# Attention passes of a graph network: who makes the one-hots of the last eleven groups

**Trace summary.** How to read it: one execution, slowest core, us unless ns; L and a number is a source line. 1 busy time by engine, 2 the same in 40 slices (tenths; PEclk the granted TensorE clock), 3 DMA queues, 4 the chain that set the end, 5 groups by cost and what they waited for, 6 DMA issues and landing times. The chain is left out here.

```text
span 6001.2 us, 111484 instructions
## 1 busy us (share of the span) xinstructions
PE 4177.3 (70%) x22034; PEld 3497.3 (58%) x22035; DVE 4335.3 (72%) x10830; ACT 2693.3 (45%) x6544; POOL 3716.4 (62%) x3882
## 2 busy tenths in 40 slices
PE   2577777747988985676676567777675677777649
PEld 2466666646764554666666556666664566666634
DVE  5888888877774137777777687777777777777764
ACT  0455555536542002545455535555554345454551
POOL 2777777744540007777777477777774777777730
PEclk7899999888999996667677666666666666666769
DMA  3577777753554743333333233333331333333317
GB/s 83 164 207 217 211 218 208 218 146 116 149 161 122 273 155 96 89 86 89 86 89 87 52 85 92 85 91 89 86 89 45 86 81 82 81 82 81 86 38 261
DMA packets 491373, 729.33 MB, mean 122 GB/s; under 512 B 79995, under 2 KB 309969, under 8 KB 491022
## 3 DMA queue, kind: packets, MB, share of 16 engines
q0 software_dynamic: 123968, 282.81, 19.5%
q1 hardware_dynamic: 239888, 354.30, 19.0%
q10 hardware_dynamic: 127166, 88.94, 4.8%
HBM read 601.60 MB, written 124.16 MB: 121 GB/s over the span
## 5 line engine op out<-in xcount | busy, mean ns | idle before, releaser
L1759 POOL DMA_INDIRECT rows<-scratch_gat,index x2496 | 2519.4, 1009 | 1388.5 <-issue 739.5
L2082 PE MATMUL sums<-xr,hot_t 128*128 x5016 | 1034.7, 373 | 268.0 <-DVE z L2002 228.6
L2082 PEld LDWEIGHTS sums<-xr,hot_t 128*128 128x128 f32 x5016 | 919.8, 275 | 322.2 <-issue 303.9
L2136 PE MATMUL sums<-mix,vhot 128*128 128x128 f32 x4992 | 1082.2, 385 | 0.9 <-issue 0.2
L922 POOL DMA_INDIRECT rows<-scratch_kv,index_ring x832 | 838.9, 1008 | 260.7 <-issue 250.5
L2136 PEld LDWEIGHTS sums<-mix,vhot 128*128 128x128 f32 x4992 | 949.1, 283 | 39.2 <-issue 0.2
L1832 ACT ACTIVATE moved_sums<-sums x624 | 372.6, 597 | 1143.0 <-PE sums L2136 1082.8
L2002 DVE TENSOR_TENSOR z<-sums,rows 128x512 f32<-128x512 f32 x624 | 428.4, 686 | 545.9 <-DMA rows<-scratch_gat,index 492.1
L1822 ACT ACTIVATE vhot<-iota,edge_local 128x128 f32<-128x128 f32 x2496 | 788.6, 390 | 0.0
L1356 PE MATMUL sums<-at_hot,lo_hot 128*128 128x200 f32 x2496 | 570.4, 377 | 3.8
L1988 DVE TENSOR_TENSOR mix<-rows,alpha 128x256 f32<-128x256 f32 x1248 | 471.8, 419 | 66.2 <-PE sums L2136 21.7
(11 more groups left out here) (511 smaller groups left out, 5751.7 us busy)
## 6 DMA issues: line engine op xcount, KB each, us to landing
piece<-scratch_adj SPq DMA_DIRECT2D x90, 1280.0 KB, 6.3
local_ring<-scratch_local_rows SPq DMA_DIRECT2D x159, 512.0 KB
scratch_spool<-rows ACTq DMA_DIRECT2D x208, 256.0 KB
vals<-scratch_spool SPq DMA_DIRECT2D x208, 256.0 KB, 2.6
scratch_adj<-stage SPq DMA_DIRECT2D x25, 1600.0 KB
rows<-scratch_gat,index POOLq DMA_INDIRECT x2496
local_ring<-scratch_local_rows ACTq DMA_DIRECT2D x53, 512.0 KB
mask<-scratch_masks SPq DMA_DIRECT2D x234, 80.1 KB
```

The source lines that it names most:

```text
L1759: eng.indirect_dma_start(rows[:, slot, q, k * LINE:(k + 1) * LINE], None, table, bass.IndirectOffsetOnAxis(ap=index[:, slot, s:s + 1], axis=0)
L2082: ins = eng.matmul(B.ps[:, at + k * D:at + (k + 1) * D], hot_t[:, slot, k * P:(k + 1) * P], queries[:, bass.ds(at_block, D)], start=True, ...
L2136: ins = eng.matmul(B.ps[:, bass.ds(of_block * D, D)], hot[:, v % MIXES, k * P:(k + 1) * P], mix[:, v % MIXES, k * D:(k + 1) * D], start=Fa ...
```

**Starting point.**

| what | value |
|---|---|
| time, median of 3 runs | 5993.08 us (5987.95 to 6163.51) |
| the profiled execution, its own time | 6002.97 us |
| its span | 6001.2 us |
| mean granted TensorE clock | 0.769 of full speed |
| busy share PE / DVE / ACT / POOL | 70% / 72% / 45% / 62% |
| L1822, ScalarE Squares of the one-hots | 2496, 390 ns each, 788.6 us busy |
| L1826, ScalarE Relus of the one-hots | 624, 722 ns each, 450.3 us busy |
| L1988, VectorE products of `weigh`, two a group | 1248, 419 ns each, 471.8 us busy |
| L2136, TensorE part products of `sum_up`, eight a group | 4992, 385 ns each, 1082.2 us busy |

**Computes.**

```python
def _gatv2(x, Wl, bl, Wr, br, att, bias, src, dst, heads, outc, concat):
    n = x.shape[0]
    xl = (x @ Wl + bl).reshape(n, heads, outc)
    e_feat = jax.nn.leaky_relu(xl[src] + (x @ Wr + br).reshape(n, heads, outc)[dst], NEG_SLOPE)
    logits = jnp.einsum('ehc,hc->eh', e_feat, att)
    m = jax.ops.segment_max(logits, dst, num_segments=n)
    a = jnp.exp(logits - m[dst])
    denom = jax.ops.segment_sum(a, dst, num_segments=n)
    a = a / denom[dst]
    out = jax.ops.segment_sum(xl[src] * a[:, :, None], dst, num_segments=n)
    ...
```

**Modification.** For groups 197 to 207 (`FIRST_DRAINED` = 208 + 1 - 12 = 197), which are weighed in the two bodies after the last scored portion, `make_hot` on ScalarE returns at once, and VectorE makes the four one-hots by one `is_equal` over 128x512, at the top of each place in the portion, ahead of the softmax steps of that place. `sum_up` waits on a new count for these groups. `one_hot` was there already and is used in the first attention layer.

```diff
--- before.py
+++ after.py
@@ -1658,6 +1658,7 @@
     OPS, TURNED, KEPT, SCORED = 24, 6, 5, 2 * PORTION_GROUPS + 1
     BEHIND = PORTION_GROUPS + PORTION_GROUPS // 2
     ASKED_FOR = STEP_GROUPS + 3
+    FIRST_DRAINED = PORTIONS * PORTION_GROUPS + 1 - BEHIND
     with ExitStack() as ctx:
         rows = B.sb(ctx, "rows", [P, RING_PORTIONS, PORTION_GROUPS, GROUP * LINE])
         index = B.sb(ctx, "index", [P, RING_PORTIONS, PORTION], I32)
@@ -1689,6 +1690,7 @@
             B.count("gat_" + n) for n in ("index", "hot", "asked", "zed", "reduced"))
         soft, turned, kept, stored = (B.count("gat_" + n) for n in ("soft", "turned", "kept", "stored"))
         hot_v, mixed, used, moved, blank = (B.count("gat_" + n) for n in ("hot_v", "mixed", "used", "moved", "blank"))
+        drain_hot = B.count("gat_drain_hot")
         wait_holder, whole = B.count("wait_holder"), B.count("maxima_whole")
         picked = [B.count(f"gat_picked{half}") for half in range(2)]
         end = make_end(z[:, :, :].rearrange("p s w -> p (s w)"), hot)
@@ -1717,6 +1719,10 @@
             if not isinstance(p, int):
                 return True
             return 0 <= p * PORTION_GROUPS + q + ahead - BEHIND < STEP_GROUPS
+
+        def drained(m):
+
+            return isinstance(m, int) and m >= FIRST_DRAINED
 
         def turned_in(k):
 
@@ -1817,6 +1823,8 @@
                     eng.activation(index[:, slot, :], B.edge_src[:, bass.ds(p * PORTION, PORTION)], ACT.Copy).then_inc(asked_index.sem, 1)
 
                 def make_hot(v, m):
+                    if drained(m):
+                        return
                     eng.wait_ge(used.sem, used.at(1) + m)
                     for k in range(GROUP):
                         ins = eng.activation(hot[:, v % MIXES, k * P:(k + 1) * P], B.iota[:, :], ACT.Square, scale=-1.0,
@@ -1990,11 +1998,17 @@
                                                     weights[:, half, :, :].to_broadcast([P, GROUP // 2, heads, dim]), ALU.mult)
                         ins.then_inc(mixed.sem, 1)
 
+                    def make_drain_hot(v, m):
+                        eng.wait_ge(used.sem, used.at(1 + m))
+                        one_hot(B, eng, over_groups(hot[:, v % MIXES, :]), m * GROUP).then_inc(drain_hot.sem, 1)
+
                     early = {1: take_ends, 2: take_carry, 4: rescale}
                     late = (scan_maxima, carry_maxima, maxima, carry_sums, add_totals)
                     for q in range(PORTION_GROUPS):
                         n = p * PORTION_GROUPS + q
                         zz = z[:, q % 2, :]
+                        if summed(p, q, 1) and drained(n + 1 - BEHIND):
+                            make_drain_hot((q + 1) % PORTION_GROUPS, n + 1 - BEHIND)
                         if scored:
                             here = landed[slot * PORTION_GROUPS + q]
                             eng.wait_ge(asked.sem, asked.at(3) + n)
@@ -2127,7 +2141,10 @@
                         eng.transpose(B.ps[:, at + P:at + 2 * P], top[:, :], B.ident[:, :]).then_inc(turned.sem, 1)
 
                     def sum_up(v, m, four):
-                        eng.wait_ge(hot_v.sem, hot_v.at(2) + m * 2)
+                        if drained(m):
+                            eng.wait_ge(drain_hot.sem, drain_hot.at(m - FIRST_DRAINED + 1))
+                        else:
+                            eng.wait_ge(hot_v.sem, hot_v.at(2) + m * 2)
                         eng.wait_ge(mixed.sem, mixed.at(RING_PORTIONS * PORTION_GROUPS + 1) + m)
                         eng.matmul(B.ps[:, bass.ds(bank_after(four, 0, 1), 8)], B.zeros[:, 0:P], B.zeros[:, 0:8],
                                    start=True, stop=True, skip_group_check=True)
@@ -2191,7 +2208,8 @@
         kept.advance(KEPT * PORTIONS)
         stored.advance(16 * (RING_PORTIONS + PORTIONS))
         whole.advance(PORTIONS + 1)
-        hot_v.advance(2 * STEP_GROUPS)
+        hot_v.advance(2 * FIRST_DRAINED)
+        drain_hot.advance(STEP_GROUPS - FIRST_DRAINED)
         mixed.advance(STEP_GROUPS + RING_PORTIONS * PORTION_GROUPS)
         used.advance(STEP_GROUPS + MIXES)
         moved.advance(STEP_GROUPS + 3)
```

**After the run.** Run time stayed within half a per cent, down by 0.47%.

The changed kernel took 5963.16 us (median; 5956.75 to 6134.17) against 5993.08 us (5985.09 to 6163.51). The ratio is 0.9953 with a 95% interval of 0.9936 to 0.9970, that is 18 to 38 us off 5993, 28 us by its middle.

What follows compares the result with a forecast made beforehand. TensorE was to replace ScalarE as the late drain's limit, saving likeliest 3.5 us, against nothing to 1 us lost in the softmax half. Net 3 us a pass, times three, is 9 us of 5993: 5984 us, range 5968 to 5999.

Steps and rivals of the forecast that it cites:

- the group at the new limit: Late drain with TensorE as the limit: about 2.2 us a group at the low clock or 1.45 us at the high one.
- the six groups: Groups 202 to 207 of a pass: 13.2 us at the low clock, 8.7 us at the high one, after 15.55 us before.
- the pace of the late drain: Late drain before the change: ScalarE's four Squares, Relu and move set the pace, 2.59 us a group.
- the next limit: Late drain after the change: VectorE needs 1.45 us a group and runs up to four buffers ahead, so TensorE limits.
- the best case of the forecast: Last six groups at TensorE's high clock: 8.7 us, the upper end of 2 to 7 us less a pass.
- a mixture from the old rows: TensorE's clock in the last six groups, between low and high: 2 to 7 us less a pass, likeliest 3.5 us.
- the softmax half: First half of the drain, bound by the softmax chain: nothing to 1 us of loss a pass.
- everything later hangs on the last move of pass three: End of pass three's drain: the last move releases VectorE at 5769.14, and everything later hangs on it.
- The strongest way to the other side: Drain: five unhidden comparisons cost 3.5 us, low-clock TensorE returns only 2 us; 1.5 us a pass slower, 5998 us.

**Why the prediction was wrong: the place and the limit were right, the group at the new limit was mis-sized.**

The prediction was 5984 us, in a range of 5968 to 5999, a gain of 9 us. Measured were 5963.16 us and a ratio of 0.9953, a gain of 28 us.

**The main cause of the outcome.** The change touches only the drain of each of the three passes, the last eleven of 208 groups: five beside the softmax chain, then six behind it. ScalarE set the pace of these last six: four Squares, a Relu and a move, 2.6 to 2.8 us a group. With the one-hots on VectorE, TensorE runs these groups without a pause and, but for the first or second, at the high level of its clock, 1.00 us a group. The six groups went from 16.56, 15.82 and 15.55 us to 6.54, 6.48 and 6.81 us, 28.1 us less; the first five groups of the drains lost 1.7 us, and 5.9 us were given back behind pass three. With VectorE making the one-hots of these six groups alone the kernel had the whole gain (ratio 0.9950, 0.9928 to 0.9973). With VectorE making the other five alone, the six groups took 15.7 to 16.8 us again. With VectorE slowed to 2.72 us a group by making each of the six comparisons three times, ScalarE being as idle as in the change, the gain was gone (ratio 0.9996, 0.9973 to 1.0018).

**Right: the pace of the late drain was ScalarE's, and TensorE would be the next limit.** After the change TensorE is busy 6.85 of 6.90 us there, and VectorE, at 0.69 + 0.75 us, runs ahead until the buffers are full.

**Wrong: the six groups were put at 8.7 to 13.2 us, likeliest near 12, and measured 6.5 to 6.8.** This is the step that failed, and it holds two errors. The first is the time of a group: the prediction added the durations of its rows (0.18 + 1.19 at the high clock) and a gap and came to 1.45 us, and to 2.2 us at the low clock. Measured, consecutive groups start 1.00 us apart at the high clock and 1.92 at the low one, since these rows overlap when TensorE does not wait. Even the best case of the forecast was 2 us a pass too slow for that. The second is the clock. The prediction took a mixture from the old rows, where in pass three the same eight products took 1.18 and 1.19 us in two of the six groups and 2.07 in the other four. But those rows come from a TensorE that waited up to 1.1 us before each group. Where it did not wait, the granted clock was 1.0 by the second of the six groups and stayed there: the products of groups 203 to 207 took 1.14 us each in all three passes. With 1.00 us a group and that clock the sum would have been about 9 us a pass instead of 3.5.

The Trainium skill (TensorE: Matmul & The Clock Gate, What's actually happening) has the array throttled by default and released by activity. The runs agree: with products of zeros in the pauses of the old kernel the part products of the last five groups took 1.14 to 1.31 us, where most took 2.07 before, and with pauses of up to 1.39 us put into the new one they went from 1.17 to 2.07.

**How pace and clock share the gain.** The clock alone gives next to nothing: with TensorE kept occupied in the old kernel, groups at the high clock still came 2.47 us apart, and the six took 0.7 us less in the mean of the passes. The pace alone was not run. An estimate: two groups back to back at the low clock start 1.92 us apart (4706.08 and 4708.00 in the kernel after), so six would take 11.5 us, 4.5 us less than before, and the remaining 4.9 us of 9.4 are the clock, which pays only together with the pace.

**Right: the softmax half loses nothing to 1 us.** Measured is 0.6 us a pass. The forecast had ScalarE's step `ex`, the exponentials, come up to 1 us earlier, since it no longer stands behind a Relu. It came 0.3 us earlier in pass three and 0.5 us later in the others, where it had waited 0.20 us only; the comparisons on VectorE made `total`, which `ex` reads, 0.7 us later. The Trainium skill (VectorE: DVE Perf Modes, The TRN2 errata) gives (N + 151) / 0.96 ns for a float32 `tensor_tensor` add, 691 ns at 512 elements; the trace has 692 ns for this comparison.

**Also wrong: that everything later hangs on the last move of pass three.** With the sums done 8 us earlier, GpSimd is last. VectorE waits 1.59 us for its last gather of maxima, and the meeting of all engines at the end of the pass waits for GpSimd's closing DRAIN, which ended 9.3 us after that gather in both kernels. VectorE's wait there went from 0.60 to 4.96 us. Together this gives 5.9 us back, which the prediction put at nothing; without it the forecast would have been further off. It came with each kernel that has the fast late drain (4.96 to 4.97 us in three traces) and with none of the others (0.60 us in four).

**The strongest way to the other side**, five comparisons that lengthen the softmax chain by 3.5 us and a TensorE that stays at the low clock, did not come: the chain grew by 0.7 us, and the clock rose.

**What stays open.** The drains give 26.4 us, less 5.9 us behind them: about 20 of about 28, inside the interval of 18 to 38 us. Where the rest lies is not shown. The scored stretches, in front of the drains, sum to 3291.4 us in the trace of before and to 3280.2 and 3277.5 in two of the change, but this does not follow the change: with VectorE making only the first five groups' one-hots, which has the time of the old kernel, it is 3275.2 us, with VectorE slowed 3285.6, and in the old kernel with the products of zeros 3293.6. What moves these sums by 10 to 20 us was not looked into. Why GpSimd's closing DRAIN ends 9.3 us after its last gather is open too.

**What to carry to other kernels.**

When a pacing engine is relieved, take the new limit's time from the distance of starts in a stretch where that engine already runs without a pause, not from the sum of the durations of rows in which it waits; on TensorE both the overlap and the granted clock change once the waits are gone. In the tail of a software pipeline the work is split by what was idle in the steady state: look at which engine is full in the tail alone, and move its work to one that has nothing left to do there. Where one engine is relieved, look at what else ends within a few us of it: here it was a row of gathers and the DRAIN behind them, which took back 5.9 of 26.4 us.

**What the runs showed of the hardware.**

- Eight float32 part products and a small zero product take 1.00 us a group back to back at the high clock, though the rows say 1.14 + 0.17 us; at the low clock 1.92 us, with rows of 2.06 and 0.21 us.
- With VectorE slowed, TensorE paused 0.75 to 1.39 us before each of groups 203 to 205, and the granted clock went from 1.0 to 0.5 in the last of these pauses, in each of the three passes. Without pauses it stayed at 1.0.
- GpSimd's DRAIN at the end of pass three ended 9.3 us after the end of its last gather, in all seven traces.
- ScalarE's four Squares of 390 ns each fill 1.26 us, not 1.56: they overlap as well, and one float32 comparison of 692 ns on VectorE does the work of these and of a Relu of 722 ns.
